# First batch of a cross-attention stage: order of the first loads, of the slab's fill and of the value projection

## The chip, the cores and the metric

The kernel runs on 1 core of one Trainium2 chip. The metric is the device time of one launch in microseconds. The output must equal the reference's in shape, type and value.

## The reference, cut to what matters

The whole computation is a gated cross-attention, a gated self-attention and a mixture of experts, on x of 8 batches x 512 tokens x 256. The change touches the first of them alone:

```python
def _L0_xattn_ref(q, k, v, Wq, bq, Wk, bk, Wv, bv, Wo, bo):
    qh = (q @ Wq + bq).reshape(B, LQ, HEADS, D_K).transpose(0, 2, 1, 3)
    kh = (k @ Wk + bk).reshape(B, LKV, HEADS, D_K).transpose(0, 2, 1, 3)
    vh = (v @ Wv + bv).reshape(B, LKV, HEADS, D_K).transpose(0, 2, 1, 3)
    scores = jnp.einsum('bhqd,bhkd->bhqk', qh, kh) * scale
    attn = jax.nn.softmax(scores, axis=-1)
    out = jnp.einsum('bhqk,bhkd->bhqd', attn, vh)
    ...
x = x + jnp.tanh(g_xattn[0]) * _L0_xattn_ref(_layernorm(x, axis=-1), ctx_512, ctx_512, ...)
x = x + jnp.tanh(g_ffn[0]) * _L0_ffn_ref(_layernorm(x, axis=-1), ...)
```

HEADS is 16, D_K is 16, ctx_512 has 512 rows of 128 per batch.

## The kernel before

The program is written engine by engine, each engine with its own list of instructions and semaphores between them. The cross-attention stage works through the 8 batches. In a batch it projects keys (K), queries (Q) and values (V), copies keys and queries with DMAs into two slabs in which four heads (a "pack") lie over one another, computes scores once for the row maxima (line 650, with VectorE's maximum at line 529), a second time transposed for the exponentials (line 664), and weighs the values (line 676). From batch 1 on, the projections of the next batch are laid between the scores of this one by the table TASKS. Only the first batch has nothing to lie beside: its projections run ahead of everything, in the order that stands at the end of each engine's function. That opening is what the change touches. It runs once per launch.

The names in it:

- **SyncE** (function `sync`) loads x into `xt`, the context into `ctx_sb`, then `wk`, `bk` (semaphore `k_consts`), `identity`, `bq`, `wq` (`q_consts`). Later `load_pack` waits on `slabs_set` and on the keys, issues six DMAs of keys into `k_slab` (line 270) and, after waiting on the queries, three of queries into `q_slab` (line 276), for each of the 4 packs in turn.
- **ScalarE** (function `scalar`) issues its own loads: `key_init` (512 KB, the constant rows of the key slab), `wv`, `bv`, `bo`, the gate and `wo`. Then it writes the upper part of the keys, `k_hi` (line 402, two halves), fills the odd heads of `k_slab` from `key_init` (line 446, 4096 elements a partition), copies the two halves of the turned rows, `xnT` (line 395), and writes `q_hi` (line 402 again).
- **VectorE** (function `vector`): `statistics` of the rows, the fill of the even heads of `k_slab` (line 552), `normalize` (line 482, which needs `rstd` from GpSimd, lines 336 to 346), then the lower parts `k_lo` and `q_lo` (line 492), and `v_new` (line 504).
- **TensorE** (function `tensor`): K (line 598), the transposes X of the normalized rows (line 588), Q (line 593), V (line 602), and then the first 32 score matmuls of line 650.
- **GpSimd** makes `rstd` from the statistics and, when `gated_bo` is there, places the values (line 361).

An instruction waits in its engine's own list: what stands behind it waits too. V's four matmuls use the banks `ps_m`, those of X and Q too. K's use `ps_t`. The matmuls here have 32-bit operands; each stands as two rows of the trace, so the 4 of Q are 8 rows.

Of the kernel before, what the change touches and what calls it, by code (L numbers as in the profile page):

```python
# [19 lines left out]
T = 512  # L20
D = 256
C = 128
P = 128
# [51 lines left out]
def cross_stage(nc, ctx, banks, side, where, x, ctxT, g_xattn, wq, bq, wk, bk, wv, bv, wo, bo, identity, key_rows, x1):  # L75
# [54 lines left out]
    consts = sem("consts")  # L130
    k_consts = sem("k_consts")
    q_consts = sem("q_consts")
    key_loaded = sem("key_loaded")
    gp_set = sem("gp_set")
    gate_ready = sem("gate_ready")
# [106 lines left out]
    def sync(sp):  # L242
# [15 lines left out]

        def load_pack(b, p, first=False):
            if first and p == 0:  # L260
                sp.wait_ge(slabs_set, 2)
            if p == 0:
                for split in (k_hi_ready, k_lo_ready):
                    sp.wait_ge(split, 2 * b + 2)
            if not first:
                sp.wait_ge(st_ready, 64 * b - 64 + 16 * p + 16)
            for r, ks in enumerate((k_hi, k_lo, k_hi)):
                for a in range(2):
                    lo = 32 * p + DK * a
                    sp.dma_start(k_words[32 * r + DK * a:32 * r + DK * a + DK, HP * p + a:HP * p + HP:2, :],  # L270
                                 ks[lo:lo + DK, :, :].bitcast(F32)).then_inc(pack_loaded[p], 16)
            if p == 0:
                for split in (q_hi_ready, q_lo_ready):
                    sp.wait_ge(split, 2 * b + 2)
            for r, qs in enumerate((q_hi, q_hi, q_lo)):
                sp.dma_start(q_words[32 * r:32 * r + 32, 2 * p:2 * p + 2, :], qs[32 * p:32 * p + 32, :, :].bitcast(F32))\
                  .then_inc(pack_loaded[p], 16)
# [104 lines left out]
        add_bias(B - 1)  # L382

    def scalar(act):
        act.dma_start(key_init[:, :, :], key_rows).then_inc(key_loaded, 16)
        act.dma_start(wv_sb[:, :], wv).then_inc(consts, 16)
        for dst, src in ((bv_sb, bv), (bo_sb, bo), (gate, g_xattn)):
            act.dma_start(dst[:, :], src.partition_broadcast(P)).then_inc(consts, 16)
        act.dma_start(wo_sb[:, :, :], wo.rearrange("(h p) n -> p h n", p=P)).then_inc(consts, 16)

        def task(kind, i, b, first=False, ps=None):
            ps = bank(kind, i) if ps is None else ps
            if kind == "X":
                act.wait_ge(xT_turned, 2 * b + i + 1)
                act.copy(xnT[:, i, :], ps).then_inc(xT_copied, 1)
            elif kind in "QK":
                done, hi, bias, ready = ((q_done, q_hi, bq_sb, q_hi_ready), (k_done, k_hi, bk_sb, k_hi_ready))[kind == "K"]
                act.wait_ge(done, 2 * b + i + 1)
                if not first:
                    for p in range(PACKS):  # L400
                        act.wait_ge(pack_loaded[p], PACK_LOAD * b)
                act.activation(hi[:, i, :], ps, ACT.Identity, bias=bias[:, i:i + 1]).then_inc(ready, 1)
            elif kind == "m":
                act.wait_ge(m_turned, b + 1)
                if not first:
                    act.wait_ge(m_loaded[i % 2], MAX_LOAD * ((b - i - 1) // 2 + i // 2 + 1))
                act.mul(m_hi[:, :], ps[0:HP, :], -1.0).then_inc(m_hi_ready, 1)
            elif kind == "T":
                act.wait_ge(oT_turned, 2 * b + i + 1)
                act.copy(oT[:, i, :], ps).then_inc(oT_copied, 1)  # L410

        def exp(b, k, h, first=False):
            i = HP * k + h
            act.wait_ge(st_ready, 64 * b + i + 1)
            if not (first and i < 8):
                act.wait_ge(pv_done, 16 * b + k - 1)
            act.activation(probs[:, i % 8, :], ps_t[:, i % T_BANKS, :], ACT.Exp, scale=DK ** -0.5).then_inc(exp_done, 1)  # L417

        def copy_o(b, p, first=False):
            act.wait_ge(pv_done, 16 * b + 4 * p + 4)  # L420
            if not first:
                act.wait_ge(o_turned, 4 * b)
            act.copy(o_pack[:, p, :], ps_o[:, :]).then_inc(o_copied, 1)

        def body(b, first=False, last=False):
            for k in range(16):
                exp(b, k, 0, first)
                for t in tasks(b, k, "A", first, last):
                    task(*t)
                for h in range(1, HP):  # L430
                    exp(b, k, h, first)
                if k % 4 == 0 and k > 0:
                    copy_o(b, k // 4 - 1, first)
                if k == 0 and not first:
                    copy_o(b - 1, 3, True)
                for t in tasks(b, k, "B", first, last):
                    task(*t)
                if last:
                    side["scalar"](act, k)


        act.wait_ge(k_consts, 16 * 2)
        for i in range(2):
            task("K", i, 0, True, ps=ps_t[:, i, :])
        act.wait_ge(key_loaded, 16)
        act.copy(k_slab[:, 1::2, :], key_init[:, 1:2, :].broadcast_to([P, HEADS // 2, T])).then_inc(slabs_set, 1)
        for i in range(2):
            task("X", i, 0)
        act.wait_ge(q_consts, 16 * 3)
        for i in range(2):  # L450
            task("Q", i, 0, True)
        act.wait_ge(consts, 16 * 5)
        act.activation(gate[:, :], gate[:, :], ACT.Tanh).then_inc(gate_ready, 1)
        side["gate"](act)
        task("m", 3, 0, True)
        body(0, first=True)
        with act.Fori(1, B - 1) as b:
            body(b)
        body(B - 1, last=True)
        copy_o(B - 1, 3, True)  # L460
        tail["scalar"] = task

    def vector(dve):
# [84 lines left out]
                    side["vector"](dve, k)  # L548

        statistics(0, True)  # L550
        dve.wait_ge(key_loaded, 16)
        dve.tensor_copy(k_slab[:, 0::2, :], key_init[:, 0:1, :].broadcast_to([P, HEADS // 2, T])).then_inc(slabs_set, 1)
        normalize(0, True)

        dve.wait_ge(k_consts, 16 * 2)
        for i in range(2):
            task("K", i, 0, ps=ps_t[:, i, :])
        dve.wait_ge(q_consts, 16 * 3)
        for i in range(2):
            task("Q", i, 0)  # L560
        dve.wait_ge(consts, 16 * 5)
        for i in range(2):
            task("V", i, 0, True)
        dve.wait_ge(gate_ready, 1)
        dve.tensor_scalar(gated_bo[:, :], bo_sb[:, :], gate[:, 0:1], None, ALU.mult).then_inc(gbo_ready, 1)
        for n in range(2):
# [11 lines left out]
    def tensor(pe):  # L578
# [123 lines left out]
        pe.wait_ge(k_consts, 16 * 2)  # L702
        for i in range(2):
            task("K", i, 0, None, ps=ps_t[:, i, :])
        pe.wait_ge(q_consts, 16 * 3)
        for kind in "XQ":
            for i in range(2):
                in_turn(kind, i, 0)
        pe.wait_ge(consts, 16 * 5)
        for i in range(2):  # L710
            in_turn("V", i, 0)
        for n in range(2):
            for c in range(HP):
                for t in range(QT):
# [1637 lines left out]
```

## Time and profile before

| | us |
|---|---|
| median of 3 runs | 1264.49 |
| lowest and highest of them | 1262.3 and 1266.15 |
| the profiled execution's own time | 1268.27 |
| span of the profiled execution | 1266.4 |
| mean granted TensorE clock | 0.965 of full |
| TensorE busy | 1143.2 (90%) |
| VectorE busy | 907.8 (72%) |
| ScalarE busy | 685.3 (54%) |
| GpSimd busy | 330.0 (26%) |

The span is the time from the first to the last instruction. Times in the views are counted from its start. The opening of the first batch ends where the first score matmul runs, 30.3 us into the span. A timeline row gives start, length, engine, line, output and input; the bracket is the engine's idle time ahead of it and what ended it.

### The profile page before, as it was taken

What the parts mean: (1) busy time and instruction counts of PE and PEld (TensorE: products, weight loads), DVE (VectorE), ACT (ScalarE), POOL (GpSimd) and SP (SyncE); (2) the same over time, 40 slices, a digit from 0 to 9 for tenths busy, and PEclk for the clock granted to TensorE, in tenths of its full rate; (3) what the DMA queues carried; (4) which work ended last, traced back from release to release, by engine and by line L of the source; (5) the groups of instructions that cost most, each with busy time, mean ns of one, the idle gap of its engine ahead of it and who ended that gap; (6) DMA issues with size and microseconds to landing.
All of it is one profiled execution on the core that took longest, in us unless ns stands there. A gap on an engine that the chain in (4) does not pass through costs nothing.

```text
span 1266.4 us, 23928 instructions
## 1 busy us (share of the span) xinstructions
PE 1143.2 (90%) x6640; PEld 727.7 (57%) x6641; DVE 907.8 (72%) x2076; ACT 685.3 (54%) x1531; POOL 330.0 (26%) x544
## 2 busy tenths in 40 slices
PE   4899999999999999979889999999988889999970
PEld 2454545545454545534356666666667778888860
DVE  3877778786867778665467888888875756666656
ACT  2266666565566666556646666666664424444430
POOL 2000101010100101004334347563443204444440
PEclk8699999999999999999999999999999999999995
DMA  4413332233313332242002452345457523333329
GB/s 108 95 27 76 68 74 69 61 92 67 83 51 75 67 85 58 59 108 72 34 18 108 143 185 104 136 165 177 143 169 281 179 56 103 98 100 100 100 91 374
DMA packets 68822, 134.82 MB, mean 106 GB/s; under 512 B 13216, under 2 KB 37152, under 8 KB 68768
## 3 DMA queue, kind: packets, MB, share of 16 engines
q1 hardware_dynamic: 60096, 110.87, 30.4%
q0 software_dynamic: 6528, 17.90, 4.0%
q10 hardware_dynamic: 2144, 5.38, 1.2%
q8 instruction: 28, 0.46, 0.1%
q14 instruction: 26, 0.21, 0.1%
HBM read 61.16 MB, written 40.98 MB: 81 GB/s over the span
## 4 chain that ended last, share of the span: by engine, by line
PE 72%; DVE 13%; ACT 5%; issue 4%; DMA 4%; SPq 1%; POOL 0%; DVEq 0%; ACTq 0%; POOLq 0%
PE at_ps_s L650 10%; PE at_ps_o L676 9%; PE at_ps_s L2019 8%; DVE xa_row_max L529 7%; PE at_ps_t L664 7%; PE at_ps_o L1277 4%; PE at_ps_t L1263 3%; PE at_ps_m L2007 3%; PE at_ps_m L593 2%; PE at_ps_m L1239 2%; PE at_ps_m L1227 2%; PE at_ps_m L626 2%; PE at_ps_s L1294 2%; DMA mo_y_in<-rows_y_scratch 2%; PE at_ps_m L1294 1%
## 5 line engine op out<-in xcount | busy, mean ns | idle before, releaser
L529 DVE TENSOR_REDUCE xa_row_max<-at_ps_s 128x1 f32<-128x512 f32 x496 | 319.2, 685 | 139.1 <-PE at_ps_s L650 138.0
L417 ACT ACTIVATE xa_probs<-at_ps_t 128x512 f32<-128x512 f32 x512 | 285.2, 597 | 184.5 <-PE at_ps_t L664 183.5
L650 PE MATMUL at_ps_s<-xa_k_slab,xa_q_slab 96*128 96x512 f32 x496 | 236.9, 480 | 15.4 <-DMA xa_q_slab<-xa_q_lo 6.9
L664 PE MATMUL at_ps_t<-xa_q_slab,xa_k_slab 100*128 100x512 f32 x512 | 211.6, 417 | 0.4 <-ACT xa_probs L417 0.4
L650 PEld LDWEIGHTS at_ps_s<-xa_k_slab,xa_q_slab 96*128 96x128 f32 x496 | 95.3, 193 | 172.7 <-DVE xa_row_max L529 140.3
L676 PE MATMUL at_ps_o<-xa_probs,xa_v_aug 128*32 128x512 f32 x1024 | 137.2, 608 | 1.0 <-ACT xa_probs L417 0.9
L336 POOL TENSOR_TENSOR xa_tick<-xa_tick 128x1 f32<-128x1 f32 x40 | 9.6, 239 | 446.1 <-PE at_ps_o L676 373.7
L664 PEld LDWEIGHTS at_ps_t<-xa_q_slab,xa_k_slab 100*128 100x128 f32 x512 | 97.8, 192 | 24.5 <-ACT xa_probs L417 12.5
L1791 ACT ACTIVATE mo_s_act<-at_ps_s 128x256 f32<-128x256 f32 x72 | 27.6, 384 | 102.7 <-PE at_ps_s L2019 102.7
L1530 POOL DMA_INDIRECT rows_x_scratch<-ro_x_rows,mo_slots x64 | 71.8, 1123 | 19.4 <-issue 19.4
L1742 POOL DMA_INDIRECT rows_y_scratch<-mo_stage,mo_dest_u x72 | 70.9, 985 | 16.4 <-issue 8.5
L1263 PEld LDWEIGHTS at_ps_t<-xa_ident,sa_probs 128*128 128x128 f32 x512 | 60.4, 145 | 24.2 <-issue 13.8
L1263 PE MATMUL at_ps_t<-xa_ident,sa_probs 128*128 128x128 f32 x512 | 69.4, 280 | 4.7 <-DVE sa_probs L1144 4.7
L1913 DVE TENSOR_TENSOR mo_h_full<-mo_s_act,at_ps_s 128x256 f32<-128x256 f32 x72 | 30.3, 421 | 56.4 <-ACT mo_s_act L1791 56.4
L1277 PE MATMUL at_ps_o<-sa_pT,sa_values 128*64 128x128 f32 x1024 | 70.6, 280 | 0.0
L1144 DVE TENSOR_SCALAR sa_probs<-sa_probs,sa_r_inv 128x512 f32<-128x512 f32 x128 | 61.6, 524 | 2.3
L2019 PE MATMUL at_ps_s<-mo_w_hi,mo_x_hi 128*128 x144 | 57.7, 401 | 5.8 <-DVE mo_x_lo L1886 4.5
L1079 ACT COPY sa_pT<-at_ps_t 128x512 f32<-128x512 f32 x64 | 37.4, 584 | 46.5 <-PE at_ps_t L1263 43.4
L972 POOL TENSOR_TENSOR sa_tick<-sa_tick 128x1 f32<-128x1 f32 x87 | 18.1, 213 | 167.1 <-DVE sa_mv L1118 110.3
L1277 PEld LDWEIGHTS at_ps_o<-sa_pT,sa_values 128*64 128x64 f32 x1024 | 55.1, 138 | 11.2 <-issue 8.3
L1179 DVE COPY sa_pT<-at_ps_t 128x512 f32<-128x512 f32 x64 | 43.7, 683 | 18.7 <-PE at_ps_t L1263 18.0
L2019 PE MATMUL at_ps_s<-mo_w_lo,mo_x_hi 128*128 x144 | 57.0, 396 | 0.0
(232 smaller groups left out, 2423.1 us busy)
## 6 DMA issues: line engine op xcount, KB each, us to landing
mo_x_tiles<-rows_x_scratch SPq DMA_DIRECT2D x72, 129.0 KB, 2.1
xa_k_slab<-xa_k_hi SPq DMA_DIRECT2D x128, 64.0 KB, 2.4
xa_q_slab<-xa_q_hi SPq DMA_DIRECT2D x64, 128.0 KB, 2.4
ro_x_rows<-sa_xn SPq DMA_DIRECT2D x16, 512.0 KB, 4.1
mo_y_in<-rows_y_scratch SPq DMA_DIRECT2D x16, 512.0 KB, 8.7
mo_stage<-in_w13T SPq DMA_DIRECT2D x9, 512.0 KB, 3.3
xa_xt<-in_x SPq DMA_DIRECT2D x8, 512.0 KB, 3.2
xa_k_slab<-xa_k_lo SPq DMA_DIRECT2D x64, 64.0 KB, 2.3
```

The lines of the kernel that those rows point to most:

```text
L417: act.activation(probs[:, i % 8, :], ps_t[:, i % T_BANKS, :], ACT.Exp, scale=DK ** -0.5).then_inc(exp_done, 1)
L529: dve.tensor_reduce(row_max[:, par, t, c:c + 1], ps, AX.X, ALU.max).then_inc(max_done, 1)
L650: pe.matmul(ps, q_slab[0:96, 2 * p + c // 2, t * P:(t + 1) * P], k_slab[0:96, HP * p + c, :], start=True, stop=True).then_inc(s_ready, 1)
L664: pe.matmul(ps_t[:, i % T_BANKS, :], k_slab[0:100, HP * p + h, c * P:(c + 1) * P], q_slab[0:100, 2 * p + h // 2, :], start=True, stop=True ...
L676: mm = pe.matmul(ps_o[32 * j:32 * j + 32, :], v_aug[:, c, HP * p + j, :], probs[:, (HP * k + j) % 8, :], start=(c == 0), stop=(c == QT - 1 ...
L1144: dve.tensor_scalar(probs[:, v % 4, a, :], probs[:, v % 4, a, :], r_inv[:, a:a + 1], None, ALU.mult)\
L1179: dve.tensor_copy(pT[:, u % 2, 1, :, :].rearrange("p c q -> p (c q)"), ps_p[:, 1, :]).then_inc(p_copied[1], 1)
L1263: mm = pe.transpose(ps_p[:, a, c * P:(c + 1) * P], probs[:, u % 4, a, c * P:(c + 1) * P], ident[:, :])
L1277: mm = pe.matmul(ps_o[KC * a:KC * a + KC, t * P:(t + 1) * P], values[:, c, :], pT[:, v % 2, a, c, :], start=(c == 0), stop=(c == QT - 1), ...
L1530: pool.indirect_dma_start(rows_x, bass.IndirectOffsetOnAxis(ap=slots[:, j, t:t + 1], axis=0), x_rows[:, j, t, :], None).then_inc(scattered ...
L1742: pool.indirect_dma_start(rows_y, bass.IndirectOffsetOnAxis(ap=dest_u[:, n:n + 1], axis=0), tile_y(n), None)\
L2019: mm = pe.matmul(ps_h[0][:, u % 2, :], x[:, 0, u % 2, h * P:(h + 1) * P], w[:, bass.ds(values[u + 2] + h * 2 * F, 2 * F)], start=(n == 0), ...
```

## The change

The change has five parts, all in the opening of the first batch.

1. ScalarE's loads come in the order `bv`, `bo`, gate, `wv`, `key_init`, `wo`; before, `key_init` was the first and `wv` the second. `wv` gets a semaphore of its own, `v_consts`.
2. VectorE normalizes the rows ahead of its fill of `k_slab`, and the fill stands behind `k_lo`.
3. ScalarE's fill of the odd heads is cut in two, four heads each: one half ahead of the copies of the turned rows, one behind them. SyncE's first key DMA waits for `slabs_set` at 3 instead of 2.
4. V's matmuls stand between those of K and the transposes, in the banks `ps_s`; `v_new` stands ahead of `q_lo`.
5. Some waits on loaded constants are dropped, where an earlier wait covers them.

```diff
@@ sync
             if first and p == 0:
-                sp.wait_ge(slabs_set, 2)
+                sp.wait_ge(slabs_set, 3)
@@ scalar
-        act.dma_start(key_init[:, :, :], key_rows).then_inc(key_loaded, 16)
-        act.dma_start(wv_sb[:, :], wv).then_inc(consts, 16)
         for dst, src in ((bv_sb, bv), (bo_sb, bo), (gate, g_xattn)):
             act.dma_start(dst[:, :], src.partition_broadcast(P)).then_inc(consts, 16)
+        act.dma_start(wv_sb[:, :], wv).then_inc(v_consts, 16)
+        act.dma_start(key_init[:, :, :], key_rows).then_inc(key_loaded, 16)
         act.dma_start(wo_sb[:, :, :], wo.rearrange("(h p) n -> p h n", p=P)).then_inc(consts, 16)
...
-        act.wait_ge(k_consts, 16 * 2)
+        def fill(half):
+            act.wait_ge(key_loaded, 16)
+            act.copy(k_slab[:, 8 * half + 1:8 * half + 8:2, :], key_init[:, 1:2, :].broadcast_to([P, HEADS // 4, T]))\
+               .then_inc(slabs_set, 1)
...
         for i in range(2):
             task("K", i, 0, True, ps=ps_t[:, i, :])
-        act.wait_ge(key_loaded, 16)
-        act.copy(k_slab[:, 1::2, :], key_init[:, 1:2, :].broadcast_to([P, HEADS // 2, T])).then_inc(slabs_set, 1)
+        fill(0)
         for i in range(2):
             task("X", i, 0)
-        act.wait_ge(q_consts, 16 * 3)
+        fill(1)
         for i in range(2):
             task("Q", i, 0, True)
-        act.wait_ge(consts, 16 * 5)
+        act.wait_ge(consts, 16 * 4)
@@ vector
         statistics(0, True)
+        normalize(0, True)
+
+        for i in range(2):
+            task("K", i, 0, ps=ps_t[:, i, :])
         dve.wait_ge(key_loaded, 16)
         dve.tensor_copy(k_slab[:, 0::2, :], key_init[:, 0:1, :].broadcast_to([P, HEADS // 2, T])).then_inc(slabs_set, 1)
-        normalize(0, True)
-
-        dve.wait_ge(k_consts, 16 * 2)
+        dve.wait_ge(consts, 16 * 4)
         for i in range(2):
-            task("K", i, 0, ps=ps_t[:, i, :])
-        dve.wait_ge(q_consts, 16 * 3)
+            task("V", i, 0, True, ps=ps_s[:, i, :])
         for i in range(2):
             task("Q", i, 0)
-        dve.wait_ge(consts, 16 * 5)
-        for i in range(2):
-            task("V", i, 0, True)
@@ tensor
             task("K", i, 0, None, ps=ps_t[:, i, :])
+        pe.wait_ge(v_consts, 16)
+        for i in range(2):
+            task("V", i, 0, None, ps=ps_s[:, i, :])
         pe.wait_ge(q_consts, 16 * 3)
         for kind in "XQ":
             for i in range(2):
                 in_turn(kind, i, 0)
-        pe.wait_ge(consts, 16 * 5)
-        for i in range(2):
-            in_turn("V", i, 0)
```

How the instructions stand on ScalarE at the start of the program, first before, then with the change (a row is line, operation, output and input, output's size, and the semaphores that it waits for):

```order
L385 DMA xa_key_init<-in_key_rows 128x1024
L386 DMA xa_wv<-in_wv 128x256
L388 DMA xa_bv<-in_bv 128x256
L388 DMA xa_bo<-in_bo 128x256
L388 DMA xa_gate<-in_g_xattn 128x1
L389 DMA xa_wo<-in_wo 128x2x256
L402 ACT_TABLE_LOAD [waits xa_k_done]
L402 ACTIVATE xa_k_hi<-at_ps_t,xa_bk 128x512 [waits xa_k_consts]
L402 ACTIVATE xa_k_hi<-at_ps_t,xa_bk 128x512 [waits xa_k_done]
L446 CAST xa_k_slab<-xa_key_init 128x8x512 [waits xa_key_loaded]
L395 COPY xa_xnT<-at_ps_m 128x512 [waits xa_xT_turned] x2
L402 ACTIVATE xa_q_hi<-at_ps_m,xa_bq 128x512 [waits xa_q_done,xa_q_consts]
```

```order
L387 DMA xa_bv<-in_bv 128x256
L387 DMA xa_bo<-in_bo 128x256
L387 DMA xa_gate<-in_g_xattn 128x1
L388 DMA xa_wv<-in_wv 128x256
L389 DMA xa_key_init<-in_key_rows 128x1024
L390 DMA xa_wo<-in_wo 128x2x256
L403 ACT_TABLE_LOAD
L403 ACTIVATE xa_k_hi<-at_ps_t,xa_bk 128x512 [waits xa_k_done] x2
L445 CAST xa_k_slab<-xa_key_init 128x4x512 [waits xa_key_loaded]
L396 COPY xa_xnT<-at_ps_m 128x512 [waits xa_xT_turned] x2
L445 CAST xa_k_slab<-xa_key_init 128x4x512 [waits xa_key_loaded]
```

The load of `key_init` went from the first place to the fifth. The table load of the activation function, which waited for the first key matmul (`xa_k_done`), waits for nothing now. The fill of `k_slab` is two rows of four heads, with the copies of `xnT` between them.

TensorE from its first matmul to the first scores, before and with the change:

```order
L598 MATMUL at_ps_t<-xa_ctx,xa_wk 128x512 [waits xa_ctx_loaded,xa_k_consts]
L598 MATMUL at_ps_t<-xa_ctx,xa_wk 128x512 [waits xa_ctx_loaded]
L588 MATMUL at_ps_m<-xa_ident,xa_xn 128x128 [waits xa_xn_ready,xa_q_consts]
L588 MATMUL at_ps_m<-xa_ident,xa_xn 128x128 x7
L593 MATMUL at_ps_m<-xa_xnT,xa_wq 128x512 [waits xa_xT_copied]
L593 MATMUL at_ps_m<-xa_xnT,xa_wq 128x512
L593 MATMUL at_ps_m<-xa_xnT,xa_wq 128x512 [waits xa_xT_copied]
L593 MATMUL at_ps_m<-xa_xnT,xa_wq 128x512
L602 MATMUL at_ps_m<-xa_wv,xa_ctx 128x256 [waits xa_q_lo_ready,xa_q_hi_ready,xa_consts]
L602 MATMUL at_ps_m<-xa_wv,xa_ctx 128x256
L602 MATMUL at_ps_m<-xa_wv,xa_ctx 128x256 [waits xa_q_lo_ready,xa_q_hi_ready]
L602 MATMUL at_ps_m<-xa_wv,xa_ctx 128x256
```

```order
L601 MATMUL at_ps_t<-xa_ctx,xa_wk 128x512 [waits xa_ctx_loaded,xa_k_consts]
L601 MATMUL at_ps_t<-xa_ctx,xa_wk 128x512 [waits xa_ctx_loaded]
L605 MATMUL at_ps_s<-xa_wv,xa_ctx 128x256 [waits xa_v_consts]
L605 MATMUL at_ps_s<-xa_wv,xa_ctx 128x256 x3
L591 MATMUL at_ps_m<-xa_ident,xa_xn 128x128 [waits xa_xn_ready,xa_q_consts]
L591 MATMUL at_ps_m<-xa_ident,xa_xn 128x128 x7
L596 MATMUL at_ps_m<-xa_xnT,xa_wq 128x512 [waits xa_xT_copied]
L596 MATMUL at_ps_m<-xa_xnT,xa_wq 128x512
L596 MATMUL at_ps_m<-xa_xnT,xa_wq 128x512 [waits xa_xT_copied]
L596 MATMUL at_ps_m<-xa_xnT,xa_wq 128x512
```

The value matmuls went from behind the queries to behind the keys, wait for `xa_v_consts` alone and write other banks. Nothing is left between the queries and the first score.

VectorE behind the statistics, before and with the change:

```order
L552 CAST xa_k_slab<-xa_key_init 128x8x512 [waits xa_key_loaded]
L482 TENSOR_SCALAR xa_xn<-xa_xt,xa_mv,xa_rstd 128x256 [waits xa_rstd_step]
L482 TENSOR_SCALAR xa_xn<-xa_xt,xa_mv,xa_rstd 128x256 x3
L492 SCALAR_TENSOR_TENSOR xa_k_lo<-at_ps_t,xa_bk,xa_k_hi 128x512 [waits xa_k_hi_ready,xa_k_consts]
L492 SCALAR_TENSOR_TENSOR xa_k_lo<-at_ps_t,xa_bk,xa_k_hi 128x512 [waits xa_k_hi_ready]
L492 SCALAR_TENSOR_TENSOR xa_q_lo<-at_ps_m,xa_bq,xa_q_hi 128x512 [waits xa_q_hi_ready,xa_q_consts]
L492 SCALAR_TENSOR_TENSOR xa_q_lo<-at_ps_m,xa_bq,xa_q_hi 128x512 [waits xa_q_hi_ready]
L504 TENSOR_TENSOR xa_v_new<-at_ps_m,xa_bv 128x512 [waits xa_v_done,xa_consts]
L504 TENSOR_TENSOR xa_v_new<-at_ps_m,xa_bv 128x512 [waits xa_v_done]
```

```order
L487 TENSOR_SCALAR xa_xn<-xa_xt,xa_mv,xa_rstd 128x256 [waits xa_rstd_step]
L487 TENSOR_SCALAR xa_xn<-xa_xt,xa_mv,xa_rstd 128x256 x3
L497 SCALAR_TENSOR_TENSOR xa_k_lo<-at_ps_t,xa_bk,xa_k_hi 128x512 [waits xa_k_hi_ready] x2
L561 CAST xa_k_slab<-xa_key_init 128x8x512 [waits xa_key_loaded]
L509 TENSOR_TENSOR xa_v_new<-at_ps_s,xa_bv 128x512 [waits xa_v_done,xa_consts]
L509 TENSOR_TENSOR xa_v_new<-at_ps_s,xa_bv 128x512 [waits xa_v_done]
L497 SCALAR_TENSOR_TENSOR xa_q_lo<-at_ps_m,xa_bq,xa_q_hi 128x512 [waits xa_q_hi_ready] x2
```

The fill (CAST) went behind `k_lo`, and `v_new` ahead of `q_lo`.

## Rows read from the trace of the kernel before

**Rows 1.** The page: the span.
```profile
span 1266.4 us, 23928 instructions
```

**Rows 2.** The chain that ended last, 0 to 60 us: start, length, what.
```profile
2.11 7.07 DMA xa_bk<-in_bk
...
9.22 2.09 PE at_ps_t L598 x2
...
11.38 1.28 ACT L402
...
12.68 1.26 ACT xa_k_hi L402 x2
13.94 3.50 ACT xa_k_slab L446
17.44 0.98 ACT xa_xnT L395 x2
...
18.55 6.51 PE at_ps_m L593 x8
...
25.09 0.70 ACT xa_q_hi L402
...
25.81 0.76 DVE xa_q_lo L492
...
27.88 2.37 DMA xa_q_slab<-xa_q_lo
...
30.84 9.67 DVE xa_row_max L529 x16
```

**Rows 3.** Timeline of TensorE: start, length, instructions, idle before and its releaser.
```profile
9.22 3.78 PE L598 MATMUL at_ps_t<-xa_ctx,xa_wk 128*128 128x512 f32 x4 [9.22 <-DMA xa_bk<-in_bk]
12.91 1.59 PE L588 MATMUL at_ps_m<-xa_ident,xa_xn 128*128 128x128 f32 x8
...
26.70 1.97 PE L602 MATMUL at_ps_m<-xa_wv,xa_ctx 128*128 128x256 f32 x8 [1.66 <-DVE xa_q_lo L492]
```

**Rows 4.** Timeline of VectorE and GpSimd, 0 to 40 us.
```profile
7.59 2.26 DVE L552 CAST xa_k_slab<-xa_key_init 128x4096 fp32r<-128x4096 f32 x1
7.83 2.07 POOL L336 TENSOR_TENSOR xa_tick<-xa_tick 128x1 f32<-128x1 f32 x1 [5.23 <-DVE xa_mv L474]
...
11.38 1.38 DVE L482 TENSOR_SCALAR xa_xn<-xa_xt,xa_mv,xa_rstd 128x256 f32<-128x256 f32 x4 [1.53 <-POOL xa_rstd L346]
...
27.91 1.49 DVE L504 TENSOR_TENSOR xa_v_new<-at_ps_m,xa_bv 128x512 f32<-128x512 f32 x2 [1.35 <-PE at_ps_m L602]
```

**Rows 5.** Timeline of SyncE's DMA issues.
```profile
17.46 1.44 SPq L270 DMA_DIRECT2D xa_k_slab<-xa_k_hi  x2
...
20.22 1.23 SPq L270 DMA_DIRECT2D xa_k_slab<-xa_k_hi  x2
26.63 1.21 SPq L276 DMA_DIRECT2D xa_q_slab<-xa_q_hi  x2
```

**Rows 6.** DMA issues, 0 to 32 us: count, KB each, us to landing.
```profile
xa_key_init<-in_key_rows ACTq DMA_DIRECT2D x1, 512.0 KB, 5.3
...
xa_wo<-in_wo ACTq DMA_DIRECT2D x1, 256.0 KB, 8.2
```

**Rows 7.** Stretches: busy time by engine, PEclk granted clock, DMA share, GB/s.
```profile
3.00:7.00 4.00, 0.00 (x0) 0.00 (x0) 1.20 (x4) 0.00 (x0) 0.00 (x0) 1.00 1.02 369
...
18.55:25.06 6.51, 6.50 (x8) 2.50 (x8) 0.75 (x1) 0.69 (x1) 0.00 (x0) 0.56 0.37 60
...
34.50:52.10 17.60, 14.47 (x27) 7.06 (x28) 15.79 (x28) 0.59 (x1) 0.00 (x0) 0.50 0.64 146
52.10:58.30 6.20, 6.20 (x16) 3.97 (x16) 4.51 (x9) 3.45 (x6) 0.00 (x0) 0.50 0.01 1
```

**Rows 8.** Line 598 over the span: duration ns min/median/max of each form.
```profile
L598 PE MATMUL at_ps_m<-xa_ctx,xa_wk x28: 590/592/594, 65.0 to 499.2; 128*128 128x512 f32 x28
...
L598 PE MATMUL at_ps_t<-xa_ctx,xa_wk x4: 1061/1061/1220, 9.2 to 11.9; 128*128 128x512 f32 x4
```

More of the change, by code:

```diff
@@ L132, in cross_stage @@
     q_consts = sem("q_consts")
+    v_consts = sem("v_consts")
     key_loaded = sem("key_loaded")
```

## Prediction

> **What bounds the kernel now.** The change touches only what stands ahead of the first score matmul, once in a launch of 1266.4 us [rows 1]. So I read the chain of waits over the first 60 us. Whatever is on it moves the rest of the kernel one for one, and nothing else there is worth anything. [Rows 2] show the chain. TensorE starts on the keys (K) at 9.22, when the load of `bk` has landed, 7.07 us after its issue. K's second half ends at 13.00 [rows 3]. ScalarE loads its function table (1.28), writes `k_hi` (1.26), fills half of the key slab (3.50) and copies the turned rows (0.98). TensorE then projects the queries, Q (6.51). `q_hi` (0.70) and `q_lo` (0.76) follow, then SyncE's three query DMAs from 26.63 [rows 5], the last of which lands at 27.88 + 2.37 = 30.25. From 30.84 on VectorE's maxima set the pace. From the start of K to that landing it is 30.25 - 9.22 = 21.03 us.
>
> The next views are the engines' timelines, for what waits beside this chain. TensorE had finished its transposes (X) at 14.50 [rows 3] and was idle until 18.55, since ScalarE copied them only behind its fill. VectorE had the normalized rows at 12.76 [rows 4], ahead of their use. V ran at 26.70, under the query DMAs: hidden already. SyncE's six key issues ran from 17.46 to 21.45 [rows 5], 5.2 us before it could issue the queries: hidden too, but with a slack that a shorter chain uses up.
>
> **The change part by part.** I count from the start of K, with "+" for us after it.
>
> *Loads.* 512 KB of `key_init` go from the first place of ScalarE's queue to the fifth. They landed 5.3 us after issue [rows 6], so they ran beside x, the context and `wk`, all ahead of `bk` in SyncE's queue. In 3 to 7 us the DMA engines were full and moved 369 GB/s [rows 7]; 512 KB at that rate are 1.4 us, the most that `bk` can gain. The least is 0, if `bk` is held by the small rows next to it. I take 1.0, nearer the upper end, since the 512 KB lay beside what `bk` stands behind. The Trainium skill (DMA: Bandwidth & Descriptors, section on queues, rings and completion order) says that each DMA engine takes turns between the queues packet by packet. By that rule alone `bk` would gain the whole 1.4 and the sum below would be 0.4 more; this trace has no run to compare with.
>
> `wv` and `key_init` come later. The worst landing on that queue was 8.2 us after issue (`wo`) [rows 6]; from an issue at about 3 us that is 11.2. K ends at about 12.0 then, and the first fill starts at 12.7, so neither is waited for.
>
> *Table load.* It waits for nothing now, so 1.28 us go under the loads. But the second `k_hi` needs K's second half, at +3.78. It ends at 3.78 + 0.03 + 0.70 = +4.5, where it ended at +4.7 before. Of the 1.28 only 0.2 is left on the chain: K is late next.
>
> *Fill in two halves.* The first half takes 3.50 / 2 = 1.75, to +6.3. The second stands behind the copies, so 1.75 leave the way to Q, and stay on the way to the key DMAs (`slabs_set` is 3 now).
>
> *V between K and X.* V starts where X did, at +3.69 (12.91 - 9.22). It took 1.97 at 26.70 [rows 3] with TensorE at 2.4 GHz. K's matmuls in the opening take 1061 ns against 590 later on [rows 8], so TensorE begins at 1.2 GHz, where V costs up to 3.94. It has been busy for 3.7 us when V begins. I take 2.2, nearer the full speed. With X's 1.59 the transposes end at 3.69 + 2.2 + 1.59 = +7.5. That is later than the first fill's +6.3, so TensorE sets the copies now. The second copy ends 0.55 later, at +8.05 (+7.8 with V at 1.97, +9.8 with 3.94); before, it was +9.2.
>
> *Rows normalized earlier.* GpSimd's step no longer lies beside VectorE's 2.26 us fill, where it took 2.07 [rows 4], so the rows come some 1.9 us earlier. Worth 0: V is ahead of X on TensorE anyway. VectorE's fill and `v_new` (1.49) [rows 4] move to about +5.3 to +9.1, under Q. If Q were done by then, `q_lo` would be late; the first half of Q is not, before +10.7 (8.05 + 0.13 + 3.66 / 2 + 0.73).
>
> *Q.* In its 6.51 us the granted clock was 0.56 in the mean [rows 7], after 4 us of idle time; at full clock it is 6.51 x 0.56 = 3.66. With the change TensorE is idle between X and Q for 0.7 us only, so I take 3.66. `q_lo` is then ready at 8.05 + 0.13 + 3.66 + 0.03 + 0.70 + 0.03 + 0.76 = +13.35.
>
> *SyncE.* The second half fill ends at 8.05 + 1.75 = +9.8. Six key issues (21.45 - 17.46 = 3.99) end at +13.8, later than `q_lo`. So the slab is the end of the chain now: the last query DMA lands at 13.8 + (30.25 - 26.63 = 3.62) = +17.4. The gain is 21.03 - 17.4 = 3.6. With V at either end it is 3.8 or 1.9. Behind it SyncE issues the other packs without a gap, as before, so they move along.
>
> *What comes back.* Nothing stands between Q and the first scores, so TensorE idles for some 5 us there and starts them at 1.2 GHz. The bound is 0 to 0.47 (1061 - 590 [rows 8]); I take 0.3, near the upper end. The 32 maxima behind it are paced by VectorE, busy 15.79 of 17.60 us while the clock was at 0.50 [rows 7], so a slow TensorE costs no more there.
>
> **Sum:** 1.0 + 3.6 - 0.3 = 4.3 us. The profiled execution took 1268.27 us by its own time (span 1266.4), 3.8 above the median of the runs shown; it would come to 1264.0. Taken from the median: 1264.49 - 4.3 = **1260.2 us**. The bounds together give 1.4 (V at half speed, no load gain, 0.5 back) to 5.2 (3.8 + 1.4). About 0.3%, or 3.8 us, is what a measurement of this kernel can tell from no change, so the forecast lies just beyond it.
>
> The Trainium skill (TensorE: Matmul & The Clock Gate, Part 1) says that where the array changes its speed varies between runs of the same kernel. By that V is 1.97 in one execution and 3.94 in another, and the sum 4.5 or 2.6. Rows show one execution.
>
> **Rivals.**
> 1. *Q stays at 1.2 GHz.* For it: Q ran so before, and the scores at 34.5 to 52.1 show 0.50 though TensorE was busy for most of it [rows 7]. Against it: the clock fell after 4 us of idleness, which are gone. The last DMA would land at 8.05 + 0.13 + 6.51 + 1.52 + 0.06 + 3.62 = +19.9, a gain of 1.1. With the load's 1.0 it is 2.1: 1262.4.
> 2. *`bk` is not earlier.* For it: between 7 and 9 us `bk` still lay beside small rows, and the loads ahead of it are otherwise the same. Against it: the full DMA engines of 3 to 7 us [rows 7]. Gain 3.3: 1261.2.
> 3. *The clock rises earlier after the opening.* From 52.1 to 58.3 TensorE was busy throughout at 0.50 [rows 7]. At full clock these 6.2 us are 3.1. If the shifted start catches that, the gain is 4.3 + 3.1 = 7.4: 1257.1. Nothing in the change aims at it.
> 4. *Slower: `key_init` lands late.* Both half fills wait for it on ScalarE, and the first stands ahead of the copies that Q needs. Landing at time L, the last DMA lands at L + 1.75 + 0.98 + 1.75 + 0.02 + 3.99 + 3.62 = L + 12.1. That is later than 30.25 from L = 18.1 on, and over 0.3% slower from L = 21.9; at L = 23 the kernel takes 1269.4. Against it: 5.3 and 8.2 us from issue to landing [rows 6].
>
> That the change does not do what it says can be left out: the order of the instructions on the engines shows each move.
>
> **How the numbers follow.** Forecast 0.54; rival 1 has 0.18, rival 2 0.18, rival 3 0.07, rival 4 0.03. With the executions' own spread of some 2 us around the median, about 0.7 of the forecast's chance lies beyond 3.8 us (0.38), with 0.07 of rivals 1 and 2 and all of rival 3 (0.07): faster 0.52. Slower 0.03. The rest is 0.45. The range is 1257.5 to 1264.0: a gain of 0.5 to 7, which holds the bounds 1.4 to 5.2, rivals 1 and 2 and the spread, and leaves out rivals 3 and 4 and the tails.
>
> **What would show it.** Right: K starts near 8.2; the table load stands ahead of it; Q's eight rows take about 3.7 us at a granted clock near 1; in the chain of waits Q is replaced by ScalarE's second half fill and SyncE's six key issues; the last query DMA lands near 25.6 to 26. Wrong: K at 9.2 (rival 2), Q at 6.5 us (rival 1), X ending beyond +9 (V at half speed), a fill that waits for `key_init` (rival 4). If the landing is 4 us earlier and the time is not, the gain is given back later, and my claim that the rest moves one for one is wrong.

## The result and the profile after

| | before | with the change |
|---|---|---|
| median of 20 runs, us | 1264.45 | 1261.08 |
| lowest and highest | 1262.3 and 1266.98 | 1257.98 and 1266.48 |
| span of the profiled execution | 1266.4 | 1260.1 |
| K starts | 9.22 | 9.68 |
| the last query DMA lands | 30.25 | 26.74 |
| the first maximum starts | 30.84 | 27.62 |

The ratio is 0.9979, with a 95% interval of 0.9970 to 0.9988: 2.7 us faster, between 1.5 and 3.8. The medians of the table lie 3.4 us apart, inside that interval. It is a real gain, and less than the 0.3% from which I counted one.

The chain of waits of the changed kernel over its first 60 us (start, length, what), against [rows 2]:

```profile
2.11 7.53 DMA xa_bk<-in_bk
...
9.68 3.78 PE at_ps_t L601 x4
13.46 2.19 PE at_ps_s L605 x8
...
16.12 1.07 ACT xa_xnT L396 x2
17.19 1.81 ACT xa_k_slab L445
...
19.02 0.79 SPq L271
...
22.43 0.59 SPq L271
...
24.37 2.37 DMA xa_q_slab<-xa_q_lo
...
26.79 0.81 PE at_ps_s L653
...
27.62 9.67 DVE xa_row_max L534 x16
...
48.88 0.76 PE at_ps_s L653
```

Three things are to be seen. K starts later than before, as `bk` took 7.53 us to land against 7.07. From K's start to the landing at 24.37 + 2.37 = 26.74 it is 17.06 us, against 21.03. And Q is not in the chain: behind the copies (16.12) come ScalarE's second half fill (17.19) and SyncE's six key issues, 19.02 to 23.02. The last row is the first TensorE instruction of the loop over the batches, 3.22 us ahead of before, where it was at 52.10.

TensorE's timeline of the same kernel (start, length, idle before in brackets), against [rows 3]:

```profile
15.48 1.04 PE L591 MATMUL at_ps_m<-xa_ident,xa_xn 128*128 128x128 f32 x8
17.34 3.67 PE L596 MATMUL at_ps_m<-xa_xnT,xa_wq 128*128 128x512 f32 x8 [0.82 <-ACT xa_xnT L396]
```

The first row is X, now 1.04 us long against 1.59; the second is Q, 3.67 against 6.5. ScalarE and VectorE in the same stretch, against [rows 4]:

```profile
4.15 1.28 ACT L403 ACT_TABLE_LOAD   x1 [4.15 <-issue]
...
9.19 1.38 DVE L487 TENSOR_SCALAR xa_xn<-xa_xt,xa_mv,xa_rstd 128x256 f32<-128x256 f32 x4 [1.83 <-POOL xa_rstd L347]
...
21.77 0.75 DVE L497 SCALAR_TENSOR_TENSOR xa_q_lo<-at_ps_m,xa_bq,xa_q_hi 128x512 fp32r<-128x512 f32 x1 [0.97 <-ACT xa_q_hi L403]
```

The table load is over at 5.43, long before the first key matmul. The normalized rows are there at 10.57, 4.9 us ahead of X. `q_lo` is ready at 22.52, and SyncE comes to its query DMAs at 23.13 only: 0.6 us of slack.

The DMA issues (count, KB, us from issue to landing), against [rows 6]:

```profile
xa_xt<-in_x SPq DMA_DIRECT2D x1, 512.0 KB, 4.7
xa_key_init<-in_key_rows ACTq DMA_DIRECT2D x1, 512.0 KB, 8.6
...
xa_wk<-in_wk SPq DMA_DIRECT2D x1, 128.0 KB, 6.8
...
xa_bk<-in_bk SPq DMA_DIRECT2D x1, 1.0 KB, 7.5
```

x landed sooner after its issue than before, `wk` and `bk` later. `key_init` landed at 2.62 + 8.6 = 11.2, ahead of its first use at 14.1.

The stretches of Q and of the first steps of the loop (busy time by engine, granted clock, DMA share, GB/s), against [rows 7]:

```profile
17.34:21.02 3.68, 3.67 (x8) 1.41 (x8) 1.78 (x3) 2.34 (x2) 0.00 (x0) 1.00 0.11 16
...
48.88:58.60 9.72, 9.71 (x28) 5.38 (x29) 7.42 (x18) 4.40 (x8) 1.43 (x3) 0.50 0.02 5
```

Q has the full clock, 1.00 against 0.56. But the loop began at half clock and stayed there for 9.7 us, where before it was 6.2: in both kernels the clock rose between 58.3 and 58.6 us of the span, and the loop of the changed one had begun sooner. That returned part of the gain. I paired the 6640 matmul rows of the two traces in order. The changed kernel is 3.22 us ahead at its first 12 score matmuls of the loop, 2.47 ahead some 10 us later, when the clock has risen in both, and 2.25 ahead from the second batch to 547 us. The profiled spans differ by 6.3 us, more than the runs do. The last matmul is 7.1 us ahead. Of that, 1.9 arise between 547 and 1010 us and 3.0 between 1015 and 1030 us, in the experts' part, which the change does not touch; from 1025 to 1030 the granted clock of the execution before was 0.72 and that of the changed one was 1.00. The intervals of the runs hold against such accidents, one pair of profiles does not.

### The profile page after: what moved, and what is told of

Same layout as the page of the kernel before. It is cut to its first block, busy times and chain, and to the rows that moved or that the text cites. A ratio compares the mean times of both kernels' runs of the same rounds, so it can differ in the third digit from the quotient of the medians.

```text
span 1260.1 us, 23923 instructions
## 1 busy us (share of the span) xinstructions
PE 1140.6 (91%) x6640; PEld 727.7 (58%) x6641; DVE 907.8 (72%) x2076; ACT 685.2 (54%) x1532; POOL 326.9 (26%) x544
## 3 DMA queue, kind: packets, MB, share of 16 engines
q10 hardware_dynamic: 2144, 5.38, 1.1%
## 4 chain that ended last, share of the span: by engine, by line
PE 72%; DVE 12%; ACT 5%; DMA 5%; issue 4%; SPq 1%; POOL 0%; DVEq 0%; ACTq 0%; POOLq 0%
PE at_ps_s L653 11%; PE at_ps_o L679 9%; PE at_ps_s L2022 8%; DVE xa_row_max L534 7%; PE at_ps_t L667 7%; PE at_ps_o L1280 4%; PE at_ps_t L1266 3%; PE at_ps_m L2010 3%; PE at_ps_m L1230 2%; PE at_ps_m L629 2%; PE at_ps_s L1297 2%; PE at_ps_m L1242 2%; PE at_ps_m L596 2%; DMA mo_y_in<-rows_y_scratch 2%; PE at_ps_m L1961 2%
## 5 line engine op out<-in xcount | busy, mean ns | idle before, releaser
L653 PE MATMUL at_ps_s<-xa_k_slab,xa_q_slab 96*128 96x512 f32 x496 | 237.7, 483 | 18.8 <-DMA xa_q_slab<-xa_q_lo 11.2
```

What stands on the lines that cost most here:

```text
L653: pe.matmul(ps, q_slab[0:96, 2 * p + c // 2, t * P:(t + 1) * P], k_slab[0:96, HP * p + c, :], start=True, stop=True).then_inc(s_ready, 1)
```

## The experiments

Each kernel was timed beside the one before, the change 20 times and the others 7 to 12 times. The landing is that of the last query DMA of the first pack, the point at which the opening ends.

| kernel | K starts | Q takes | landing | ratio to before (95%) |
|---|---|---|---|---|
| before | 9.22 | 6.51 | 30.25 | 1 |
| the change | 9.68 | 3.68 | 26.74 | 0.9979 (0.9970 to 0.9988) |
| the change again | 9.46 | 3.68 | 26.25 | 0.9981 (0.9969 to 0.9992) |
| its loads as before | 9.38 | 3.68 | 26.90 | 0.9971 (0.9959 to 0.9984) |
| its V behind Q | 9.49 | 5.38 | 27.47 | 0.9982 (0.9968 to 0.9996) |
| its fill in one piece | 9.49 | 3.69 | 27.46 | 0.9982 (0.9968 to 0.9997) |
| before, loads alone | 9.52 | 6.56 | 30.59 | 1.0006 (0.9992 to 1.0019) |
| before, split fill alone | 9.33 | 5.38 | 27.52 | 0.9978 (0.9967 to 0.9990) |
| before, V alone | 9.29 | 3.69 | 27.49 | 0.9980 (0.9969 to 0.9991) |
| before, table load alone | 9.27 | 5.89 | 29.12 | 1.0008 (0.9994 to 1.0023) |
| change, `bk` apart | 8.43 | 3.68 | 25.75 | 0.9962 (0.9949 to 0.9974) |
| change, slab by half | 9.48 | 3.69 | 25.63 | 0.9958 (0.9942 to 0.9974) |
| all of it | 8.98 | 3.68 | 24.37 | 0.9953 (0.9937 to 0.9969) |
| all of it, loads as before | 7.65 | 6.08 | 26.15 | 0.9962 (0.9947 to 0.9976) |

The ratios resolve 1.5 us or so at best, so single terms are read from the profiles, one execution of each kernel, and the sums from the ratios.

### 1. The loads back, and the loads alone

```diff
# the change with before's order; the same exchange, the other way round, on the kernel before
+        act.dma_start(key_init[:, :, :], key_rows).then_inc(key_loaded, 16)
+        act.dma_start(wv_sb[:, :], wv).then_inc(v_consts, 16)
         for dst, src in ((bv_sb, bv), (bo_sb, bo), (gate, g_xattn)):
...
-        act.dma_start(wv_sb[:, :], wv).then_inc(v_consts, 16)
-        act.dma_start(key_init[:, :, :], key_rows).then_inc(key_loaded, 16)
```

> The change with ScalarE's loads in the order of before (key_init first, wv second). Theory A (moving key_init behind cost the start of the keys 0.46 us, since bk then lies beside more small rows): K starts at 9.2 us, the last query DMA lands at 26.3 against 26.74 with the change, ratio to before about 0.9975. Rival B (where bk lands varies from execution to execution and has nothing to do with the order): K starts anywhere between 9.1 and 9.7, and the landing follows it with the same 17.1 us.

The chain of waits of this kernel, the load of `bk`, V and the last query DMA:

```profile
2.11 7.23 DMA xa_bk<-in_bk
...
13.16 2.67 PE at_ps_s L605 x8
...
24.54 2.36 DMA xa_q_slab<-xa_q_lo
```

> The kernel before with only the order of ScalarE's loads changed. Theory A: K starts at 9.6 instead of 9.22 and the last query DMA lands at 30.7, some 0.4 us slower, too little for the time to tell; key_init lands at 11.2, so that VectorE's fill waits for it and the rows are normalized at about 14.9, still ahead of ScalarE's copies. Rival B: K at 9.2, landing 30.25.

With `key_init` first, K started at 9.22, 9.38, 9.33, 9.29 and 9.27 in the five profiles that have it so and wait for `bk`. With `key_init` behind, it started at 9.68, 9.52, 9.49, 9.49, 9.48 and 9.46. The two sets do not overlap, and their means (9.30 and 9.52) are 0.2 apart: theory A has the sign, and its 0.46 was twice too large. The move of the loads costs K's start 0.2 us; alone on the kernel before it shows no change of the whole time (1.0006). That the first kernel landed at 26.90 all the same is V, 2.67 us there against 2.19: the clock rose later.

### 2. V behind Q again, and the fill in one piece

```diff
# V behind Q, on the change (VectorE's v_new likewise behind q_lo)
-        pe.wait_ge(v_consts, 16)
-        for i in range(2):
-            task("V", i, 0, None, ps=ps_s[:, i, :])
         pe.wait_ge(q_consts, 16 * 3)
         for kind in "XQ":
             for i in range(2):
                 in_turn(kind, i, 0)
+        pe.wait_ge(v_consts, 16)
+        for i in range(2):
+            in_turn("V", i, 0)
```

> The change with the value matmuls and v_new back behind the queries. Theory A (V between K and X is worth something only because it keeps TensorE at 2.4 GHz): X ends at 15.1, the copies are set by ScalarE's first half fill and end at 17.1, Q starts at 17.2 after 2 us of idle time and takes 6.5 us at a granted clock near 0.5, landing at 28.9, 2.2 us later than with the change. Rival B (2 us of idle time are too short for the clock to fall): Q takes 3.7 us, the landing is 26.7 as with the change, and V's place is worth nothing; the first scores then run at full clock, 0.3 us better than the change.

The stretch of Q in it (busy time by engine, granted clock, DMA share, GB/s), and the chain of waits there:

```profile
16.90:22.28 5.38, 5.37 (x8) 2.02 (x8) 0.83 (x2) 2.34 (x2) 0.00 (x0) 0.68 0.28 44
```

```profile
16.90 5.38 PE at_ps_m L596 x8
...
25.10 2.37 DMA xa_q_slab<-xa_q_lo
...
27.51 0.52 PE at_ps_s L653
```

Neither theory had it right. TensorE was idle for 2.56 us ahead of Q, and Q, at a granted clock of 0.68 in the mean, took 5.38 us, between the 3.7 and the 6.5. The first score took 0.52 us, as before: V ahead of it keeps the clock up there, as theory B said. The landing is 0.7 to 1.2 us later than in the two profiles of the change.

```diff
# the fill in one piece, on the change; slabs_set is 2 again
-        fill(0)
+        act.wait_ge(key_loaded, 16)
+        act.copy(k_slab[:, 1::2, :], key_init[:, 1:2, :].broadcast_to([P, HEADS // 2, T])).then_inc(slabs_set, 1)
         for i in range(2):
             task("X", i, 0)
-        fill(1)
```

> The change with ScalarE's fill in one piece ahead of the copies. Theory A (the split moves Q by 1.7 us, but SyncE's six key issues, which wait for the second half, take most of it back): copies end at 18.8, Q starts at 18.9 and takes 3.7 us, q_lo is ready at 24.1, the last query DMA lands at 27.8, 1.1 us later than with the change. Rival B (Q falls to 1.2 GHz in the 2.4 us of idle time): Q takes 6.5 us and the landing is at 30.6, so that the split is worth nearly the whole gain.

Its chain of waits, the copies, Q and the last query DMA:

```profile
17.49 0.98 ACT xa_xnT L396 x2
...
18.61 3.69 PE at_ps_m L596 x8
...
25.10 2.36 DMA xa_q_slab<-xa_q_lo
```

Theory A: in the two profiles of the change Q started 1.3 and 1.7 us sooner, and the landing was 0.7 and 1.2 sooner.

### 3. Each part alone on the kernel before

```diff
# split fill alone
-        act.copy(k_slab[:, 1::2, :], key_init[:, 1:2, :].broadcast_to([P, HEADS // 2, T])).then_inc(slabs_set, 1)
+        fill(0)
         for i in range(2):
             task("X", i, 0)
+        fill(1)
```

> The kernel before with only ScalarE's fill cut in two, one half ahead of the copies and one behind. Theory A (earlier copies also shorten TensorE's idle time ahead of Q to 2.4 us, and part of Q then runs at full clock, as the change with V behind Q showed with 5.38 us): Q starts at 16.9, takes 5 to 5.6 us, the last query DMA lands at about 27.4 to 27.9, 2.4 to 2.9 us before that of before. Rival B (the split is worth only its 1.65 us): Q takes 6.5 us, landing at 28.6.

```profile
15.84 0.98 ACT xa_xnT L395 x2
...
16.96 5.38 PE at_ps_m L598 x8
...
25.15 2.37 DMA xa_q_slab<-xa_q_lo
```

```diff
# V alone (and v_new between k_lo and q_lo; wv on v_consts)
+        pe.wait_ge(v_consts, 16)
+        for i in range(2):
+            task("V", i, 0, None, ps=ps_s[:, i, :])
         pe.wait_ge(q_consts, 16 * 3)
         for kind in "XQ":
             for i in range(2):
                 in_turn(kind, i, 0)
-        pe.wait_ge(consts, 16 * 5)
-        for i in range(2):
-            in_turn("V", i, 0)
```

> The kernel before with only V (and v_new) moved between K and X. Theory A (V's worth is TensorE's clock in Q): the copies end at 18.4 as before, Q starts at 18.55 but takes 3.7 us instead of 6.5, the last query DMA lands at 27.4, 2.8 us earlier, and the first scores start 0.3 us slower; so V alone gives about as much as the whole change does. Rival B (moving V off the place behind Q gives nothing, as V was hidden there): Q takes 6.5 us and the landing stays at 30.25.

```profile
17.51 0.98 ACT xa_xnT L396 x2
...
18.63 3.69 PE at_ps_m L594 x8
...
25.12 2.37 DMA xa_q_slab<-xa_q_lo
```

These are the chains of waits of the two kernels, copies, Q, last query DMA. Theory A held in both. The split alone is worth 2.7 us at the landing: 1.6 by the earlier copies, 1.1 by a shorter idle time and so a faster Q. V alone is worth 2.8, and here the copies end where they ended before (18.49 against 18.42). V was hidden already in its old place, and moving it gives everything by what it does to TensorE's clock. The change, which has both, gives 3.5 to 4.0 and not 5.5, since both repair the same Q, and SyncE's six issues come to the front.

```diff
# table load alone
-        act.wait_ge(k_consts, 16 * 2)
         for i in range(2):
             task("K", i, 0, True, ps=ps_t[:, i, :])
```

> The kernel before with only ScalarE's wait for the key constants dropped, so that the table load waits for nothing. Theory A (K's second half is late next): k_hi's second half ends 0.2 us earlier, the fill, the copies and the landing too: 30.0 instead of 30.25, no change that the time can tell. Rival B (the whole 1.28 us of the table load leave the chain): landing at 29.0.

```profile
9.27 3.45 PE at_ps_t L597 x4
...
12.75 0.69 ACT xa_k_hi L402
...
18.05 5.89 PE at_ps_m L592 x8
...
26.74 2.38 DMA xa_q_slab<-xa_q_lo
```

In this chain of waits `k_hi` ends at 12.75 + 0.69 = 13.44, 4.17 after K's start, against 4.72 before. K itself was 0.33 shorter in this execution, so 0.2 is the table load's: theory A. The landing at 29.12 is early by 1.1. That is the number of theory B (29.0), but not by its cause: 0.6 of it is Q, at 5.89 instead of 6.51, and 0.3 is K, which are the clock of this execution again. The whole time does not show it (1.0008).

### 4. What holds the change now

```diff
# slab by half, on the change
             if first and p == 0:
-                sp.wait_ge(slabs_set, 3)
+                sp.wait_ge(slabs_set, 2)
+            if first and p == 2:
+                sp.wait_ge(slab_rest, 1)
...
-               .then_inc(slabs_set, 1)
+               .then_inc((slabs_set, slab_rest)[half], 1)
```

> The change with SyncE's first key DMA waiting for VectorE's fill and the first half fill only, the third pack's for the second half. Theory A (in the change the second half fill and the six key issues are the chain, but q_lo is ready only 0.6 us before them): the key issues start at 17.2, the query issues at 22.6, landing at 26.2 against 26.74; 0.5 us, no more. Rival B (the second half fill is the whole of what holds the landing): landing at 24.9, 1.8 us earlier.

```profile
21.21 0.76 DVE xa_q_lo L500
...
23.28 2.35 DMA xa_q_slab<-xa_q_lo
```

In its chain of waits `q_lo` (21.21) stands ahead of the query DMAs again; the fill and the key issues have left it. The landing, 25.63, is 0.6 ahead of the change that started K at the same time (9.46, landing 26.25). K was 0.1 shorter here (3.69 against 3.79), so 0.5 is the edit's: theory A, the slack and no more.

```diff
# bk apart, on the change
-        for dst, src in ((wk_sb, wk), (bk_sb, bk)):
-            sp.dma_start(dst[:, :], src).then_inc(k_consts, 16)
+        sp.dma_start(wk_sb[:, :], wk).then_inc(k_consts, 16)
+        sp.dma_start(bk_sb[:, :], bk).then_inc(bk_loaded, 16)
...
+        act.wait_ge(bk_loaded, 16)
+        act.copy(bk_seen[:, :], bk_sb[:, 0:1])
         for i in range(2):
             task("K", i, 0, True, ps=ps_t[:, i, :])
...
-        pe.wait_ge(k_consts, 16 * 2)
+        pe.wait_ge(k_consts, 16)
```

The copy of one column is there to hold the wait for `bk`. It was put there so that the first `k_hi` has one wait only: in the kernel before, where it had two, the table load took one of them and stood behind K. No run here has the wait for `bk` on `k_hi` itself.

> The change with bk on a semaphore of its own, so that K waits for wk and the context alone. Theory A: K starts at 8.9 instead of 9.5 to 9.7, and all behind it moves by the same 0.6 us: landing at 26.1 against 26.74. Rival B (V then runs at half clock for longer, since TensorE's clock rises no earlier): X ends as late as before, landing at 26.7.

K started at 8.43 and the landing was at 25.75, 17.3 us behind it (17.06 and 16.79 in the change's two profiles). V took 2.48 us in the chain. So K's start moved by 1.0 to 1.25 and the landing by 0.5 to 1.0: theory A, with a part of theory B. The ratios of these two edits (0.9958 and 0.9962) lie 2.9 and 2.4 us below the 0.9981 of the change timed in the same rounds, where the landings are 0.6 and 0.5 us ahead. With intervals of some 1.5 to 2 us to either side the runs do not tell whether there is more to them than the landing shows.

```diff
# all of it: the two edits above, V behind Q as in 2, and
-        fill(0)
         for i in range(2):
             task("X", i, 0)
-        fill(1)
+        fill(0)
         for i in range(2):
             task("Q", i, 0, True)
+        fill(1)
```

> A version made from the profile of the change: bk has a semaphore of its own, so K waits for wk alone; the copies stand ahead of both half fills and the second half fill behind q_hi; SyncE's first key DMA waits for VectorE's fill and the first half fill only, the DMAs of the third pack for the second half; V is back behind Q. Theory A (the chain is start of K, K, X, copies, Q, q_lo, query DMAs, with SyncE's key issues hidden): K starts at 8.5, Q at 14.4 and takes 3.7 to 5.4 us, the last query DMA lands at 23.8 to 25.0, 1.7 to 3 us earlier than with the change, ratio to before about 0.995 to 0.996. Rival B (Q runs at 1.2 GHz since TensorE was busy for too short a time ahead of it): Q takes 6.5 us, landing at 26.1, 0.6 us better than the change.

```profile
1.64 7.30 DMA xa_wk<-in_wk
...
8.98 3.78 PE at_ps_t L608 x4
...
13.73 1.07 ACT xa_xnT L401 x2
14.81 1.81 ACT xa_k_slab L450
16.63 0.79 SPq L276
...
20.03 0.59 SPq L276
...
21.96 2.41 DMA xa_q_slab<-xa_q_lo
...
24.41 0.52 PE at_ps_s L660
```

This is its chain of waits. VectorE's timeline has the last `q_lo` of the opening here:

```profile
19.38 0.75 DVE L504 SCALAR_TENSOR_TENSOR xa_q_lo<-at_ps_m,xa_bq,xa_q_hi 128x512 fp32r<-128x512 f32 x1 [0.96 <-ACT xa_q_hi L408]
```

The landing, 24.37, is in theory A's range, although K started at 8.98 and not at 8.5. But its chain is not the measured one. SyncE's six key issues are not hidden: the first half fill and the issues stand between the copies and the query DMAs, and `q_lo` was ready at 20.13, 0.5 us before SyncE came to the queries at 20.68. So K's start, X, the copies, a half fill and the key issues hold this version, and Q does not, by 0.5 us. The copies follow X at once, and TensorE was idle for 0.82 us ahead of Q, which took 3.68 (its timeline). The landing is 5.9 us ahead of before, and the first score is a fast one (0.52), with V ahead of it. The ratio, 0.9953, is the lowest of all; its interval is clear of no change and overlaps those of the two edits it is made of.

The same with `key_init` first again:

```diff
+        act.dma_start(key_init[:, :, :], key_rows).then_inc(key_loaded, 16)
+        act.dma_start(wv_sb[:, :], wv).then_inc(v_consts, 16)
         for dst, src in ((bv_sb, bv), (bo_sb, bo), (gate, g_xattn)):
...
-        act.dma_start(wv_sb[:, :], wv).then_inc(v_consts, 16)
-        act.dma_start(key_init[:, :, :], key_rows).then_inc(key_loaded, 16)
```

> The better version (e8_best) with ScalarE's loads in the order of before, key_init first. Theory A (the change's order of loads holds wk up by 1.3 us: it landed 5.9 to 6.0 us after issue with key_init first, 6.8 to 7.3 with it behind, though bk differs by 0.2 to 0.4 only): K starts at 7.7, SyncE's key issues at 15.3, the last query DMA lands at 23.1, 1.3 us before e8_best's 24.4, ratio near 0.9943. Rival B (the start of K is not what holds this version): landing at 24.4. Rival C (TensorE starts so early that Q falls into the half clock): Q takes 6.5 us, landing at 25.3.

```profile
4.10 7.98 DMA xa_wq<-in_wq
...
12.12 1.98 PE at_ps_m L598 x8
...
14.86 6.08 PE at_ps_m L603 x8
...
23.75 2.40 DMA xa_q_slab<-xa_q_lo
```

K started at 7.65, since `wk` landed 6.0 us after its issue and not 7.3, as theory A had it. But X then had to wait for `wq`, until 12.12, and TensorE ran at half speed through all of X (1.97) and most of Q (6.08, with some 0.85 us from start to start up to its sixth row and 0.43 at the end). That is rival C, by 2.4 us of Q, and X's wait comes on top: the landing is 26.15, where C had 25.3, and 1.8 us later than with the later start. The whole time does not tell the two versions apart (0.9962 and 0.9953). Whether the clock had risen had K started as early and X not waited, no run tells.

The last kernel is the change itself, without an edit.

> The change itself, once more. Theory A (the first scores start 3.2 us earlier in every execution, and what stands in the whole time beside that is where the clock's steps fall): landing at 26.5 to 26.9 again, ratio 0.997 to 0.998. Rival B (the first profile was a good one, and Q or V run at half clock in others): Q at 5 us or more, landing at 28 or later.

```profile
13.96 1.80 ACT xa_k_slab L445
15.76 0.97 ACT xa_xnT L396 x2
...
23.89 2.36 DMA xa_q_slab<-xa_q_lo
```

Theory A: the landing, 26.25, lies a little ahead of the range I gave, with V at 2.12 us in the timeline, and the ratio is the same within its interval. In this chain of waits the copies stand behind ScalarE's first half fill, and not behind X as in the first profile.

## Why the prediction came out as it did

**The load of `bk`: the step that failed.** I took 1.0 us of gain, by laying the 512 KB of `key_init` beside what stands ahead of `bk`. It was a loss of 0.46 in the first profile and of 0.2 in the mean of the profiles. x did gain, 4.7 us from issue to landing against 5.1. `wk` lost more, 6.8 against 5.9, and `bk` with it. The loads that now run at that time are `bv`, `bo` and `wv`, with rows of 1 KB. That these rows are the cause is argued from the order; no run separates them from `key_init`. K started at 9.68, where I had it near 8.2, and the landing at 26.74 is, for that reason, behind the 25.6 to 26 that I gave. The Trainium skill (DMA: Bandwidth & Descriptors, Queues, rings and completion order) says that each DMA engine goes from queue to queue by packets. I drew a gain of 1.4 us from it, and the trace disagrees with that number. The rule does not give it either: `key_init`'s turns were not set free, the loads next in ScalarE's queue took them. My lower bound of 0 for this step was too high, since I excluded a loss without a row that excludes it.

**The table load:** 0.2 of its 1.28 us on the chain, as worked out; the run with this edit alone shows 0.2, once K's shorter time is taken off.

**V between K and X:** 2.2 us taken, 2.19 in the chain. Over the seven profiles with V there, the timeline gives its eight rows between 1.89 and 2.88 us. The Trainium skill (TensorE: Matmul & The Clock Gate, Part 1) says that the point where the speed changes varies from run to run, and these rows agree. X was over-priced: 1.59 taken, 1.04 measured, as TensorE was at full speed by then. "TensorE sets the copies" was a near thing: I had the first half fill 1.2 us ahead of X. In the first profile the fill ended at 14.08 + 1.90 = 15.98 and the first copy began at 16.12; in the second the fill was the later one. So V's 2 us stand beside the fill and cost next to nothing on the chain.

**Q at full clock:** 3.66 taken, 3.68 measured. Rival 1 did not come, and the run of V alone shows that this was the heart of the gain: 2.8 us at the landing. Rival 3 did not come either: the loop's stretch at half clock was not shorter but 3.5 us longer.

**SyncE as the new end of the chain:** right, with 0.6 us between it and `q_lo` (I had 0.45), and the run that removed this wait gained 0.5.

**`key_init` late (rival 4):** it landed at 11.2 and was first used at 14.1; nothing waited for it.

**The first scores at half clock:** 0.3 taken, 0.81 - 0.52 = 0.29 measured.

**The sum.** From K's start to the landing I had +17.4, measured +17.06: a gain of 4.0 instead of 3.6. With -0.46 for `bk` in place of +1.0, and -0.3, that is 3.2 at the first maximum, where I had 4.3. The forecast of 1260.2 stands against 1261.08; rival 2 (`bk` not earlier) had 1261.2 and came nearest, in the number and in what happened. From there on I had the rest move one for one. It moved by 2.25 us in the profiled execution, since the loop's first stretch at half clock was 3.5 us longer. With other executions' clocks it is another number: in the second profile of the change the first scores were 4.0 us ahead and the loop 3.7, and it kept 3.6 to 547 us. The ratio's 2.7 us lie in between. Over the 13 kernels of the table the gain by the ratio is within 0.9 us of the gain at the landing in 11. The exceptions are the change again (4.0 at the landing, 2.4 by the ratio) and the table load alone (1.1 and -1.0). So "one for one" holds in the main, but not more closely than that. The outcome fell to "no change by 0.3%", to which I had given 0.45 and "faster" 0.52, with the sign as forecast.

## What to carry to other kernels

When an operation is hidden in one place, ask what it would do for TensorE's clock in another: as a filler ahead of a long matmul on the chain it gave 2.8 us here, though it had cost nothing where it was. Two edits that repair the same slow matmul do not add up; look which wait ends last after the first of them, and price the second from there. Before counting on a load to come earlier, look which loads take the place of the one moved, and whether a small one (1 KB of `bk`) must be waited for at all: a semaphore of its own moved K by 1 us and the landing by 0.5 to 1.0.

## What the runs showed of the hardware

- In the opening, the granted clock reads 1.00 where TensorE plainly runs at half speed: before, it reads 1.00 from 9.22 to 13.00, and K's matmuls took 1061 ns there against 590 later [rows 8]; and in the better version with the loads as before Q took 6.08 us in a stretch that reads 1.00. The durations of the rows decide there.
- The idle time ahead of Q alone does not tell its speed. With V between K and X, TensorE was idle for 0.8 to 2.8 us and Q took 3.7 us each time (7 profiles). With V behind Q it took 3.68 after 0.82 us of idleness, 5.4 after 2.35 and 2.56, 5.89 after 3.86 and 6.51 after 4.05, but also 6.56 after 1.83 and 6.08 after 0.77, where X had waited 1.78 and 0.69 us for its data and all its rows ran at half speed (1.94 and 1.97 us). In the kernel before and in the better version X's last rows ran at full speed already, 0.11 us from start to start against 0.21 for its first ones. So V between K and X did not raise the clock sooner; it kept TensorE busy until later.
- Before, ScalarE's first `k_hi` had two waits, and the table load ahead of it had taken over one of them. So one wait more, on data that was there by then, put its 1.28 us behind the key matmul: it started at 11.38, and at 4.13 in the kernel before with that wait dropped.
- GpSimd's 0.19 us operation took 2.07 us beside VectorE's fill of 2.26 us [rows 4], and 0.19 when the fill stood elsewhere.
